# A CIN kernel: w1 in ten parts, pairs spread over the first groups, the last block's sums on VectorE, and six matmuls of zeros at the start

### What is the reference?

```python
x0 = x; xk = x
for idx, s in enumerate([128, 128, 128]):
    w = weights[idx].reshape(F0, fk, s)
    out = jnp.einsum('bid,bjd,ijs->bsd', x0, xk, w) + biases[idx][None, :, None]
    outs.append(out); xk = out
res = jnp.concatenate(outs[1:], axis=1)
return jnp.sum(res, axis=-1)
```

### What was edited?

w1 comes in ten parts of four fields, one for each group. The high and low halves of the parts are shared out anew over ACT, DVE and POOL. The pair products and layer 0's matmuls of the first block's successors stand between the groups instead of in one run behind a block (DVE_FIRST, PE_FIRST). The single ones for the diagonal tile are sent for each half by its own queue. The first product tiles need only the first part of w0's sum. In the last block DVE also empties group 8 and makes the last two sums. Ahead of everything PE multiplies a tile of zeros six times, into a PSUM tile that is written over later.

```diff
-W1P = 8
+W1P = 4
+WARM = 6
+def act_groups(b):
+    return ACT_GROUPS if b < NB - 1 else ACT_GROUPS[:-1]
+def dve_fields(b):
+    return [i for q in range(NQ) if q not in act_groups(b) for i in fields_of(q)]
...
-PE_FIRST = {(a - 1) * NQ + 9: st for st, (a, e) in enumerate(FIRST) if a}
-DVE_FIRST = {(a - 1) * NQ + 8: st for st, (a, e) in enumerate(FIRST) if a}
-FIRST_END = FIRST[-1][0] * NQ + 2
-DVE_SECOND = {FIRST_END + t: t for t in range(NT)}
-PE_SECOND = {FIRST_END + 2 + 2 * t: t for t in range(NT)}
-SPLIT_FIRST = {a * NQ: st for st, (a, e) in enumerate(FIRST) if a}
+DVE_FIRST = {4: ((1, 0),), 5: ((1, 1), (1, 2)), 6: ((1, 3),), 7: ((1, 4), (1, 5)), 8: ((1, 6),)}
+PE_FIRST = {6: ((1, 0), (1, 1), (1, 2)), 7: ((1, 3),), 8: ((1, 4), (1, 5)), 9: ((1, 6),)}
+DVE_FIRST.update({11 + t: ((2, t),) for t in range(NT)})
+PE_FIRST.update({12 + t: ((2, t),) for t in range(NT)})
+DVE_FIRST.update({28 + t: ((3, t),) for t in range(NT)})
+PE_FIRST.update({29 + t: ((3, t),) for t in range(NT)})
+SPLIT_FIRST = {10: 1, 19: 2}
-ACT_WEIGHTS = {1: (1,), 3: (2,), 5: (3,), 7: (4,)}
-DVE_WEIGHTS = {0: (0,), 4: (2,), 7: (4,)}
+ACT_WEIGHTS = {0: (3, 4, 5), 1: (6, 7), 3: (8, 9)}
+DVE_WEIGHTS = {2: 6, 4: 8}
...
+        zeros = tm[:, 2:4, :].rearrange("p a s -> p (a s)")
...
             load_pairs(0)
             for q in range(NW):
+                if q == 7:
+                    load_pairs(1)
                 at = w1_part(q)
                 sp.dma_start(w1raw[:, at, :], w1[:, at, :]).then_inc(w1_in[q], 16)
-            load_pairs(1)
             load_pairs(2)
+            load_diagonal(0)
...
+            set_ones(sp, 1)
...
+            pool.memset(zeros, 0.0).then_inc(zeroed, 1)
             pool.memset(ones[:, :], 1.0).then_inc(ones_set, 1)
             pool.memset(xd[:, :, :, :, :], 0.0).then_inc(ones_set, 1)
-            for q in (1, 3):
+            for q in range(1, NW, 2):
                 low_weights(pool, q)
...
+                if b == NB - 1:
+                    break
...
-            high_weights(0)
+            for q in range(3):
+                high_weights(q)
...
-            for a, b, p in ((0, NT - 1, R3), (NT - 1, NT, rows_of(NT - 1))):
-                dve.tensor_tensor(w0s[0:p, a:b, :], w0s[0:p, a:b, :], w0b[0:p, a:b, :], ALU.add).then_inc(w0_ready, 1)
-            for t in range(NT):
+            pair_weights(0, 2, R3)
+            make_pairs(0, 0)
+            make_pairs(0, 1)
+            pair_weights(2, NT - 1, R3)
+            pair_weights(NT - 1, NT, rows_of(NT - 1))
+            for t in range(2, NT):
                 make_pairs(0, t)
+            for q in (0, 2):
+                low_weights(dve, q)
             split_low(0)
+            low_weights(dve, 4)
...
+            dve.wait_ge(pool_done, (NB - 1) * POOL_OPS + 3)
+            dve.wait_ge(mac_done, (NB - 1) * ND + len(dve_fields(NB - 1)))
+            dve.tensor_tensor(hs[:, :, :], hs[:, :, :], acc[:, (NB - 1) % 2, :, :], ALU.add).then_inc(last_ready, 1)
+            dve.wait_ge(last_ready, 1)
+            dve.wait_ge(g_summed, NB - 2)
+            dve.tensor_tensor(o1t[:, (NB - 1) % 2, :], hs[:, 0, :], hs[:, 1, :], ALU.add).then_inc(last_ready, 1)
...
-            pe.wait_ge(w0_ready, 2)
+            pe.wait_ge(zeroed, 1)
+            for k in range(WARM):
+                pe.matmul(p_p[RING - 1][:, :], zeros[:, 0:128], zeros[:, 128:128 + HB], start=True, stop=True)
             for t in range(NT):
+                pe.wait_ge(w0_ready, 1 if t < 2 else 3)
                 layer0(0, t)
```

More of the change, by code:

```diff
@@ L28 @@
 ACT_GROUPS = (1, 3, 6, 8)
-DVE_GROUPS = tuple(q for q in range(NQ) if q not in ACT_GROUPS)
 RING = 5
@@ L37, in fields_of @@
     return range(4 * q, min(4 * q + 4, F))
-DVE_FIELDS = [i for q in DVE_GROUPS for i in fields_of(q)]
-ND = len(DVE_FIELDS)
+def act_groups(b):
+    return ACT_GROUPS if b < NB - 1 else ACT_GROUPS[:-1]
+def dve_fields(b):
+    return [i for q in range(NQ) if q not in act_groups(b) for i in fields_of(q)]
+ND = len(dve_fields(0))
 PE_PAIRS = {9 + 4 * t: t for t in range(NT)}
@@ L84, in macs @@
     b, q = divmod(g, NQ)
-    return b * ND + len([i for i in DVE_FIELDS if i < 4 * q + 4])
+    return b * ND + len([i for i in dve_fields(b) if i < 4 * q + 4])
 def taken(g):
     b, q = divmod(g, NQ)
-    return b * len(ACT_GROUPS) + len([a for a in ACT_GROUPS if a <= q])
+    return b * len(ACT_GROUPS) + len([a for a in act_groups(b) if a <= q])
 def cin_kernel(nc: bass.Bass, xp, xq, xt, w0, b0, w1, b1, w2, b2, out, tail):
@@ L140, in cin_kernel @@
         w2_in, w0_in, bias_in, b1_in, b2_in = sem("w2_in"), sem("w0_in"), sem("bias_in"), sem("b1_in"), sem("b2_in")
-        tail_ready = sem("tail_ready")
-        ones_in, xn_in = sem("ones_in"), [sem(f"xn_in{k}") for k in range(2)]
+        tail_ready, last_ready = sem("tail_ready"), sem("last_ready")
+        ones_in, xn_in = [sem(f"ones_in{k}") for k in range(2)], [sem(f"xn_in{k}") for k in range(2)]
         xa_in = [sem(f"xa_in{k}") for k in range(2)]
@@ L146, in cin_kernel @@
         xs_in = [sem(f"xs_in{t}") for t in range(NT)]
-        ones_set = sem("ones_set")
+        ones_set, zeroed = sem("ones_set"), sem("zeroed")
         w0_ready, w1h_ready, b2_ready = sem("w0_ready"), sem("w1h_ready"), sem("b2_ready")
@@ L162, in low_weights, with set_ones @@
                .then_inc(w1l_ready[q], 1)
+        def set_ones(eng, k):
+            eng.wait_ge(ones_set, 2)
+            with nc.allow_non_contiguous_dma(reason="single ones, once"):
+                for b in range(GB):
+                    eng.dma_start(xd[D * b:D * b + D, k, :, b, F:FX], ones[0:D, :]).then_inc(ones_in[k], 16)
         block = ctx.enter_context(nc.Block())
@@ L186, in load_diagonal @@
             def load_diagonal(c):
+                if c == 0:
+                    sp.wait_ge(ones_set, 2)
                 if c >= 2:
@@ L245, in _ @@
                 pool.tensor_tensor(su[:, :], tm[:, 0, :], tm[:, 1, :], ALU.add).then_inc(pool_done, 1)
-                for k in (2, 3):
+                for k in range(2, len(act_groups(b))):
                     pool.wait_ge(t_ready, 4 * b + k + 1)
@@ L249, in _ @@
                     pool.tensor_tensor(su[:, :], su[:, :], tm[:, k, :], ALU.add).then_inc(pool_done, 1)
+                n += len(act_groups(b)) - 4
                 pool.wait_ge(pool_done, n + 3)
@@ L265, in _ @@
             with nc.allow_non_contiguous_dma(reason="short bias columns"):
-                for k, b in enumerate((b0, b1, b2)):
+                for k, b in ((0, b0), (2, b2)):
                     act.dma_start(bias[:, k:k + 1], b.rearrange("(s a) -> s a", a=1)).then_inc(bias_in, 16)
@@ L269, in _ @@
             act.dma_start(b1row[:, :], b1.rearrange("(a s) -> a s", a=1).broadcast_to([128, S])).then_inc(b1_in, 16)
+            set_ones(act, 0)
             def high_weights(q):
@@ L287, in scale_group @@
                 elif k == 0:
-                    act.wait_ge(w0_ready, 2)
+                    act.wait_ge(w0_ready, 3)
                 act.wait_ge(p_ready, g + 1)
@@ L311, in finish_y2 @@
                 act.activation(y2[:, 0:n], y2_p[:, 0:n], ACT.Identity, bias=b2x[:, 0:1]).then_inc(y2_ready, 1)
-            high_weights(0)
-            act.wait_ge(bias_in, 48)
+            for q in range(3):
+                high_weights(q)
+            act.wait_ge(bias_in, 32)
             split_o0(0)
@@ L325, in _ @@
                         split_o0(SPLIT_FIRST[slot])
-                    if slot in ACT_WEIGHTS and c == 0:
+                    if c == 0 and slot in ACT_WEIGHTS:
                         for k in ACT_WEIGHTS[slot]:
@@ L333, in _ @@
                         copy_g(b - 1)
-                    if q in ACT_GROUPS:
+                    if q in act_groups(b):
                         scale_group(b, q)
@@ L369, in mac_group @@
                 for j, i in enumerate(fields_of(q)):
-                    n = DVE_FIELDS.index(i)
+                    n = dve_fields(b).index(i)
                     src, dst = p_p[g % RING][:, S * j:S * j + S], acc[:, b % 2, n % 2, :]
@@ L383, in _, with pair_weights @@
             dve.wait_ge(w0_in, 32)
-            for a, b, p in ((0, NT - 1, R3), (NT - 1, NT, rows_of(NT - 1))):
-                dve.tensor_tensor(w0s[0:p, a:b, :], w0s[0:p, a:b, :], w0b[0:p, a:b, :], ALU.add).then_inc(w0_ready, 1)
-            for t in range(NT):
+            def pair_weights(a, e, p):
+                dve.tensor_tensor(w0s[0:p, a:e, :], w0s[0:p, a:e, :], w0b[0:p, a:e, :], ALU.add).then_inc(w0_ready, 1)
+            pair_weights(0, 2, R3)
[4 more added lines that the diff above has]
+            for t in range(2, NT):
                 make_pairs(0, t)
-            dve.wait_ge(bias_in, 48)
+            for q in (0, 2):
+                low_weights(dve, q)
+            dve.wait_ge(bias_in, 32)
             split_low(0)
+            low_weights(dve, 4)
             dve.tensor_scalar(b2x[:, :], bias[:, 2:3], float(D), None, ALU.mult).then_inc(b2_ready, 1)
@@ L398, in _ @@
```

(30 more changed lines are left out.)

### What did one profiled run look like?

How to read it: one execution, slowest core, us unless ns; L and a number is a source line. 1 busy time by engine, 2 the same in 40 slices (tenths; PEclk the granted TensorE clock), 3 DMA queues, 4 the chain that set the end, 5 groups by cost and what they waited for, 6 DMA issues and landing times.

```text
span 1264.8 us, 18794 instructions
## 1 busy us (share of the span) xinstructions
PE 1228.1 (97%) x4884; PEld 910.1 (72%) x4884; DVE 983.5 (78%) x3223; ACT 659.8 (52%) x2219; POOL 812.1 (64%) x776
## 2 busy tenths in 40 slices
PE   4899999999999999999999999999999999999997
PEld 3677777777777777777777777777777777777776
DVE  4788888888886488888888887388888888887383
ACT  3355555555554255555555555255555555555263
POOL 3466776676766277766676766267666777677274
PEclk9999999999999999999999999999999999999998
DMA  6541112222211111112222111121112222110000
GB/s 173 187 150 54 37 39 60 61 62 61 57 54 41 39 54 54 28 55 62 62 61 62 50 55 33 48 57 46 34 60 62 62 62 58 52 52 26 11 1 3
DMA packets 63214, 72.23 MB, mean 57 GB/s; under 512 B 25975, under 2 KB 34810, under 8 KB 62851
## 3 DMA queue, kind: packets, MB, share of 16 engines
q1 hardware_dynamic: 62127, 70.05, 19.1%
q10 hardware_dynamic: 980, 0.99, 0.3%
HBM read 69.95 MB, written 1.05 MB: 56 GB/s over the span
## 4 chain that ended last, share of the span: by engine, by line
PE 97%; issue 1%; DVE 1%; DMA 1%; ACT 0%; POOL 0%; ACTq 0%; POOLq 0%; DVEq 0%
PE p L452 24%; PE p L453 23%; PE p L454 23%; PE o_p L429 15%; PE g_p L466 5%; PE y_p L479 5%; PE y_p L505 1%; DMA tm<-w 1%; DVE z L354 0%; DVE w1l L161 0%; ACT tm L291 0%; DVE acc L379 0%; POOL su L249 0%; ACT o0h L280 0%; DVE w0s L385 0%
## 5 line engine op out<-in xcount | busy, mean ns | idle before, releaser
L379 DVE SCALAR_TENSOR_TENSOR acc<-p,xn,acc 128x128 f32<-128x128 f32 x2688 | 741.9, 341 | 201.6 <-PE p L454 199.7
L291 ACT ACTIVATE tm<-p,xn 128x128 f32<-128x128 f32 x2048 | 584.3, 368 | 540.4 <-PE p L454 497.0
L452 PE MATMUL p<-w1h,o0h 128*128 128x512 f32 (+1 forms) x1280 | 626.1, 489 | 17.8 <-issue 11.8
L249 POOL TENSOR_TENSOR su<-su,tm 128x512 f32<-128x512 f32 x256 | 343.9, 1343 | 247.6 <-ACT tm L291 247.6
L453 PE MATMUL p<-w1l,o0h 128*128 128x512 f32 (+1 forms) x1280 | 500.9, 391 | 0.0
L454 PE MATMUL p<-w1h,o0l 128*128 128x512 f32 (+1 forms) x1280 | 500.6, 391 | 0.0
L452 PEld LDWEIGHTS p<-w1h,o0h 128*128 128x128 f32 x1280 | 241.9, 189 | 132.8 <-issue 50.6
L453 PEld LDWEIGHTS p<-w1l,o0h 128*128 128x128 f32 x1280 | 242.7, 190 | 99.1 <-issue 52.2
L454 PEld LDWEIGHTS p<-w1h,o0l 128*128 128x128 f32 x1280 | 241.7, 189 | 52.6
L245 POOL TENSOR_TENSOR su<-tm 128x512 f32<-128x512 f32 x128 | 184.5, 1442 | 135.0 <-ACT tm L291 134.5
L429 PE MATMUL o_p<-z,w0s 117*128 117x512 f32 (+4 forms) x476 | 231.8, 574 | 11.4 <-DVE z L354 11.4
(11 more groups left out here) (19 smaller groups left out, 132.6 us busy)
## 6 DMA issues: line engine op xcount, KB each, us to landing
xs<-xp SPq DMA_DIRECT2D x186, 234.0 KB
xa<-xq SPq DMA_DIRECT2D x31, 234.0 KB
xs<-xp SPq DMA_DIRECT2D x31, 156.0 KB
xd<-xt SPq DMA_DIRECT2D x256, 9.8 KB, 1.7
w2s<-w SPq DMA_DIRECT2D x1, 2496.0 KB, 14.3
xn<-xt SPq DMA_DIRECT2D x1, 2418.0 KB, 11.5
gs<-w SPq DMA_DIRECT2D x4, 512.0 KB, 9.2
xs<-xp SPq DMA_DIRECT2D x2, 351.0 KB
```

The costliest lines, as they stand in the source:

```text
L249: pool.tensor_tensor(su[:, :], su[:, :], tm[:, k, :], ALU.add).then_inc(pool_done, 1)
L291: mul = act.activation(tm[:, k, S * j:S * j + S], p_p[g % RING][:, S * j:S * j + S], ACT.Copy, scale=xn[:, b, i:i + 1])
L379: dve.scalar_tensor_tensor(out=dst, in0=src, scalar=xn[:, b, i:i + 1], in1=dst if n else b1row[:, :], op0=ALU.mult, op1=ALU.add)\
L452: pe.matmul(dst, high, wh, start=True, stop=False)
```

### What were the times without the change?

| what | us |
| --- | --- |
| time, median of 3 runs | 1266.47 (1264.89 to 1267.24) |
| the profiled execution's own time | 1266.72 |
| its span | 1264.8 |
| PE busy | 1228.1 (97%) |
| DVE busy | 983.5 (78%) |
| POOL busy | 812.1 (64%) |
| ACT busy | 659.8 (52%) |

### What did the forecast say?

TensorE was taken to set the time in the steady part, which the change leaves alone. Gains of 11 us at the start, 2 in blocks 1 and 2 and 3.3 at the end sum to 16: 1250.5 us, range 1246 to 1257.

### Did it help?

The edit saved 0.71% of the run time.

The kernel after the change takes 1257.45 us (median of six runs, 1256.43 to 1258.02) against 1266.48 us in the runs beside it: ratio 0.9929, 95% interval 0.9916 to 0.9942, 9.0 us faster. The profiled execution took 1257.64 us with a span of 1255.8, also 9.0 less than before. Forecast were 1250.5 us and a range of 1246 to 1257: the direction held, the size did not.

What follows compares the result with a forecast made beforehand.

Steps and rivals of the forecast that it cites:

- 11 us up to block 1: Start, block 0: smaller w1 parts and spread pairs bring block 1 from 35.90 to 25 us, gaining about 11 us.
- 2 us behind it: Blocks 1 and 2: a full clock and fewer waits give some 2 us more.
- 3.3 at the end: End of the kernel: less wait for the last sums, a held clock and shorter g_sum, counted as 3.3 us in all.
- Smaller parts and spread pairs remove waits: Start: groups begin once their own four fields are there and the separate pair stage goes; 11.8 us were waits and low clock.
- Block 1 at 25 us: Start: w1's supply limits block 0; last part lands near 20, its copies near 23, block 1 begins at 25 us.
- the allowance: End of block 0: from w1's last two copies near 23 us to the start of block 1 at 25.
- The zeros should have the clock up when real work starts: Start: zero matmuls ahead of everything should raise PE's clock, which was 0.68 in 30 to 40 us.
- 2 us less wait for the last sums: End: DVE takes group 8 and both last sums, shortening PE's 4.23 us wait for o1t by 2 us.
- if the clock then holds: End: the last 78 matmuls cost 0.108 us each, 8.4 us, and g_sum half: 2.4 us more gained.
- The slower way that I named: Start: half-clock zeros past the first pairs, queued loads and pairs, block 1 at 40 us: 1270 us; slower had chance 0.03.

### Why was the prediction right in direction and wrong in size?

The change gained 9.0 us, and the main cause is the start: block 1 begins at 30.19 us instead of 35.90, because PE waits less for the halves of w1 and for pairs; in block 0 it is idle for 3.5 us instead of 7.5. Another 1.0 us is won by the last group, and 2.3 us behind it. Forecast were 16 us. In terms of the sum: 11 us up to block 1 were 5.7; 2 us behind it were 1.7 by block 4, of which 0.7 went again in the long middle; 3.3 at the end were 2.3.

**Smaller parts and spread pairs remove waits: right, though the worth of the spread is not settled.** With w1 put back into parts of eight fields, with their order and shares, the last group came 2.0 us later, and the kernel took 2.9 us more than one that ran beside it and differs from the change only by lacking the zeros. With the pair products alone put back into runs the last group came 2.45 us later in the traced execution, but the times (1.4 us more, runs overlapping) don't settle it. The spread also acts elsewhere than forecast. I had counted it against the run of pairs between block 0 and block 1; with that run back, block 1 began at 29.99 us, no later, but ran its first twelve matmuls at half clock, and block 2 began at 46.28 us instead of 42.69. The two undoings and the end's 1.6 to 1.9 us make about 6.2 of the 9.0 us; the rest (the split of w0's sum, the sending of the ones, or parts of the change acting together) was not separated.

**Block 1 at 25 us: this step failed.** I rightly saw that w1's supply sets block 0, and put the last copies near 23 us; VectorE's and POOL's last low halves were done at 21.7 and 22.6. From there I allowed 2 us to block 1; it took 7.6. What I left out is what stands in queue behind one late part. The change puts the second stage's pair loads ahead of the last three parts of w1, so the eighth part lands at 18.8 us. ScalarE works in order and was told to copy that part before scaling group 1: it sat 2.42 us with group 1 complete, and group 6 on PE lacked its PSUM tile. VectorE's first pair product stood behind the ninth part's low half, so PE waited 1.2 and 0.8 us for products; VectorE was busy 3.47 of 3.50 us from 21 to 24.5 us. So four groups and 14 short matmuls were still to run from 20.6 us on, the first of them between waits and the next at half clock (0.51 in 24.5 to 28 us). With the loads of the pairs moved behind w1 and nothing else, the eighth part was copied from 16.52 us, block 1 began at 27.38 and the span fell by 2.7 us; the median, 1254.89 us, lies inside the forecast range. The order of loads is thus 2.8 of the 5.2 us that were missing at block 1. The other 2.4 are the allowance itself: with the loads moved, too, 6.4 us lay between the last low half (20.98 us) and block 1. They held three groups, the 14 short matmuls and a wait of 1.04 us for o0's halves, and VectorE was busy without a break from 21 to 24.5 us. The Trainium skill's page "DMA: Bandwidth & Descriptors", section "Two DMAs through the same engine are not ordered", says that within one queue of one DMA engine descriptors start in order. This trace agrees as far as it goes: the part behind the pairs was copied at 18.82 us and the same part without them at 16.52. SyncE also issued it later, at 13.62 us behind 2.8 us of pair issues, and no run separates the two.

**"The zeros should have the clock up when real work starts": failed.** They did raise it: their own matmuls came 0.85 us apart up to about 7 us and 0.43 apart behind that, and layer 0, begun 1.05 us later than without the zeros, ended 0.38 us sooner. But PE then sat 2.08 us for the low half of o0, and the granted clock of the first groups was 0.55, that is mostly at 1.2 GHz. Without the zeros the start of block 0, of block 1, of the last group and the end were each within 0.03 us of the change's: here they are worth nothing. Keeping PE busy through that gap held the clock at 1.00 and ran 14 matmuls in 14 to 17.5 us where 8 ran, yet block 1 began at 30.12 us, since group 6 then waited 1.87 us for its tile instead of 0.46. So the first fall of the clock cost nothing. The Trainium skill's page "TensorE: Matmul & The Clock Gate", section "HAM oscillation — how this bites in real kernels", describes bursts shorter than the waits between them that start slow every time. Block 0 agrees in part: it ran at 0.55 after the first pause and at 0.51 in 24.5 to 28 us after a stretch in which PE was busy 1.49 of 3.50 us, but the burst ahead of the first pause, 10.35 us of zeros and layer 0, was longer than the pause of 2.08.

**The end: the wait was right, the clock was not.** I forecast 2 us less wait for the last sums; it was 1.91 (4.23 to 2.32), and with the sums back on POOL it was 4.23 again. g_sum fell by 0.62 us. But I counted 1.3 of the 2.4 us that I gave for "if the clock then holds", and it did not hold: it fell inside the last 78 matmuls (0.58 in 1244 to 1247 us), which took 10.39 us, more than the 10.16 of before. A run that filled the 2.32 us gap with idle matmuls had them done in 8.73 us, so the gap does set it, and 1.66 us lay there in the traced execution (0.9 us by the medians). Together, 1.91 and 0.62 less 0.23 make the 2.3 us.

**The slower way that I named** (zeros running past the first pairs, copies and pairs queued up, block 1 at 40 us) did not come: block 1 was at 30.19 us. Both of its parts were there in small. The zeros held layer 0 back from 8.79 to 9.84 us, which cost nothing, and one late part held an engine that works in order, which cost the 2.8 us told above.

### What carries over to other kernels?

When a load is cut into parts, look for what each engine has in its order behind the wait for each part: one part that comes late holds all the scaling, copying and pairing that follows it on that engine, needed or not. Order the loads by the first use that blocks, then let the engine empty what is ready ahead of a copy that may have to wait. A clock that is raised or kept up by idle work was worth nothing here where a pause followed before the real work, nor where another engine ended PE's wait; it was worth 1.66 us in the traced execution where 78 matmuls in a row were all that was left.

### What did the runs show of the hardware?

- Behind pauses of 2.08 and 2.32 us on PE the granted clock was 0.55 and 0.58 in a stretch of 3.5 and 3 us; with two idle matmuls in each pause it was 1.00. Where it falls differs: with the same 2.32 us pause at the end, g_sum and the 78 matmuls took 0.81 and 10.39 us in one kernel and 1.37 and 11.17 in another, whose last group had merely come 2 us later.
- A slow first stretch need not show in the granted clock. Without the zeros, 14 to 17.5 us is listed at 1.00 with 8 matmuls in it, just as many as with the zeros at 0.55; only the time for one, 3.31 us for 8 or 0.41 each against 0.25 in the steady part, tells it:

```profile
14.00:17.50 3.50, 3.31 (x8) 2.66 (x9) 2.44 (x8) 1.89 (x3) 2.21 (x2) 1.00 1.13 250
```

- The landing of the same load moved by 1.1 us between executions of two kernels that have the same instructions up to there (18.82 and 19.94 us), and the start of block 1 by 2.3.
